# Two quantised chunks per activation, and the next-but-one window's loads issued half a window tail earlier

### What does this kernel compute?

```python
x = layernorm(x + attn(x, K, V))      # gelu(x K^T), scaled by its l2 norm, times V
# feed-forward
h = bit_linear(x, w1)                 # act_quant(x) @ weight_quant(w1).T, 1024 -> 4096
h = depthwise_conv1d(h, conv_w, conv_b)   # 3 taps along the tokens
h = silu(h)
x = layernorm(x + bit_linear(h, w2))  # act_quant(h) @ weight_quant(w2).T, 4096 -> 1024

def act_quant(x):
    scale = 127.0 / clip(max(abs(x), axis=-1), 1e-5)
    return clip(round(x * scale), -128, 127) / scale
```

### Which lines change?

The activation that writes `hq_sb` is emitted for odd chunks only, over two chunks (512 columns) at once. At a window's end, `emit_sprep` and `emit_win_loads` of window w + 2 move from behind the second half's tail to a place directly behind the finals, ahead of the second half's reload of y, and swap their order; in the head of the phase they swap too.

```diff
--- before.py
+++ after.py
@@ -908,12 +908,15 @@
             i32tr[:, i2], hc_buf[:, sl], CQ, None, ALU.add),
             W(st["i32ac"][k % 2], sc.cur("ve")), "ve")
         hc_last[k] = sc.cur("ve")
-        O("scalar", lambda s, sl=sl, i2=i2: s.activation(
-            hq_sb[:, sl], i32tr[:, i2], AF.Identity, bias=m256c[:]),
-            W(lastB["hq"] if k == 0 else None, consts_ok,
-              sc.cur("ve"), sc.cur("ac")), "ac")
-        st["i32ac"][k % 2] = sc.cur("ac")
-        hq_cnt[k] = sc.cur("ac")
+        if k % 2 == 1:
+            O("scalar", lambda s, k=k: s.activation(
+                hq_sb[:, (k - 1) * TW:(k + 1) * TW], i32tr[:],
+                AF.Identity, bias=m256c[:]),
+                W(lastB["hq"] if k == 1 else None, consts_ok,
+                  sc.cur("ve"), sc.cur("ac")), "ac")
+            st["i32ac"][0] = sc.cur("ac")
+            st["i32ac"][1] = sc.cur("ac")
+            hq_cnt[k] = sc.cur("ac")
 
     def emit_mm4_octet(w, ks, hq_cnt, mm4_done):
         for k in ks:
@@ -1032,8 +1035,8 @@
     lastB["S0"] = sc.cur("ve")
     lastB["yqTw0"] = sc.cur("pe")
     if nW > 1:
+        s_oks[1] = emit_sprep(1)
         win_loads[1] = emit_win_loads(1)
-        s_oks[1] = emit_sprep(1)
     st["nxt"] = emit_finals(0)
     sc.mark("w_head")
 
@@ -1064,15 +1067,15 @@
         emit_tail_c0(w, yld, rh2_ok, mm4_done)
         if w + 1 < nW:
             st["nxt"] = emit_finals(w + 1)
+        if w + 2 < nW:
+            s_oks[w + 2] = emit_sprep(w + 2)
+            win_loads[w + 2] = emit_win_loads(w + 2)
         yld = O("sync", lambda s, w=w: s.dma_start(
             out=y_win[:],
             in_=y_sc[TW * w + 128:TW * w + 256, :]),
             W(lastB["ywin"], last["y"]), "qyl", 16)
         emit_tail_c1(w, yld, rh2_ok, mm4_done)
         lastB["hq"] = sc.cur("pe")
-        if w + 2 < nW:
-            win_loads[w + 2] = emit_win_loads(w + 2)
-            s_oks[w + 2] = emit_sprep(w + 2)
         win_loads.pop(w)
         s_oks.pop(w)
```

### What does the profiler show before the change?

How to read it: one execution, slowest core, us unless ns; L and a number is a source line. 1 busy time by engine, 2 the same in 40 slices (tenths; PEclk the granted TensorE clock), 3 DMA queues, 4 the chain that set the end, 5 groups by cost and what they waited for, 6 DMA issues and landing times.

```text
span 4596.5 us, 54076 instructions; the slowest of 8 cores (4583.2 to 4596.5 us)
## 1 busy us (share of the span) xinstructions
PE 2621.9 (57%) x14308; PEld 1456.3 (32%) x14308; DVE 2193.0 (48%) x4783; ACT 1284.2 (28%) x2286; POOL 903.0 (20%) x1329
## 2 busy tenths in 40 slices
PE   3466677677776777535454545455545554545554
PEld 2233344444443444223222223222222222322222
DVE  2355455554555555234444444445444444444546
ACT  0111111111111111133334334333333433433332
POOL 1111100000000000023223223222322322322232
PEclk9788878888888888766666666666666666666667
DMA  6633222222222221220000000000000000000000
GB/s 103 145 99 99 85 65 69 64 61 62 61 62 61 71 77 54 93 86 1 24 23 1 24 24 1 24 24 10 14 24 24 1 24 24 1 24 23 10 15 33
DMA packets 174256, 204.98 MB, mean 45 GB/s; under 512 B 111456, under 2 KB 127872, under 8 KB 172928
## 3 DMA queue, kind: packets, MB, share of 16 engines
q1 hardware_dynamic: 144752, 117.61, 8.4%
q0 software_dynamic: 29200, 83.90, 7.3%
HBM read 159.52 MB, written 58.74 MB: 47 GB/s over the span
## 4 chain that ended last, share of the span: by engine, by line
DVE 34%; PE 26%; ACT 16%; issue 11%; DMA 7%; another core or an unknown queue 2%; DVEq 2%; POOL 1%; ACTq 1%; SPq 0%; POOLq 0%
PE pA L556 10%; DVE ca L798 7%; ACT ca L786 7%; DVE mg L828 5%; PE pB L493 5%; ACT hq_sb L911 4%; PE pA L925 4%; DVE hc_buf L904 4%; DVE i32tr L907 4%; ACT hc_buf L824 2%; DMA wtmp<-w 2%; DVEq L86 2%; DMA kbt<-k 2%; DVE g_sb L506 1%
## 5 line engine op out<-in xcount | busy, mean ns | idle before, releaser
L925 PE MATMUL pA<-W2T,hq_sb 128*128 128x512 bf16 x1024 | 364.2, 534 | 618.4 <-ACT hq_sb L911 597.9
L493 PE MATMUL pB<-xT_sb,KT 128*128 128x256 bf16 x4096 | 589.0, 292 | 159.7 <-ACT g_sb L502 158.7
L809 POOL TENSOR_TENSOR hc_buf<-ca 128x256 f32<-128x256 f32 x512 | 371.9, 726 | 1503.7 <-DVE i32tr L907 1302.8
L769 PE MATMUL pB<-yqTw,W1T 128*128 128x258 bf16 x2816 | 481.5, 332 | 238.1 <-DVE htr L780 238.0
L798 DVE SCALAR_TENSOR_TENSOR ca<-htr,cwb_sb,ca 128x256 f32<-128x256 f32 x512 | 308.3, 602 | 473.4 <-ACT ca L786 473.4
L786 ACT ACTIVATE ca<-htr,cwb_sb 128x256 f32<-128x256 f32 x512 | 307.1, 600 | 676.1 <-DVE htr L780 662.7
L493 PEld LDWEIGHTS pB<-xT_sb,KT 128*128 128x128 bf16 x4096 | 390.4, 104 | 273.0 <-issue 174.2
L556 PE MATMUL pA<-V_sb,g_sb 128*128 128x512 bf16 x2048 | 473.4, 396 | 0.0
L901 POOL TENSOR_TENSOR hc_buf<-hc_buf,S_sb 128x256 f32<-128x256 f32 x512 | 372.3, 727 | 486.2 <-DVE S_sb L884 413.9
L246 POOL DMA_DIRECT2D wtmp<-w x256 | 138.0, 540 | 1579.8 <-DVE wqb L311 1181.5
L769 PEld LDWEIGHTS pB<-yqTw,W1T 128*128 128x128 bf16 x2816 | 310.6, 115 | 399.0 <-issue 312.3
(11 more groups left out here) (118 smaller groups left out, 2392.6 us busy)
## 6 DMA issues: line engine op xcount, KB each, us to landing
wtmp<-w POOLq DMA_DIRECT2D x256, 256.0 KB, 3.3
x_sb<-x SPq DMA_DIRECT2D x16, 1024.0 KB, 7.6
y_sc<-y_sb SPq DMA_DIRECT2D x16, 1024.0 KB, 5.0
y_win<-y_sc SPq DMA_DIRECT2D x32, 512.0 KB, 3.4
out<-y_win SPq DMA_DIRECT2D x32, 512.0 KB, 2.7
kbt<-k POOLq DMA_DIRECT2D x32, 256.0 KB, 4.1
V_sb<-v POOLq DMA_DIRECT2D x1, 8192.0 KB, 58.3
yqT_sc<-yqT_sb SPq DMA_DIRECT2D x32, 256.0 KB, 2.6
```

What stands on the lines that cost most here:

```text
L493: O("tensor", lambda t, ss=ss, j=j, lo=lo, hi=hi: t.matmul(pB[:, lo:hi], KT[:, j * S + 128 * ss: j * S + 128 * (ss + 1)], xT_sb[:, j * TA: ...
L769: r = t.matmul(mp[:, lo:hi], W1T[:, j * H + 128 * hc: j * H + 128 * (hc + 1)], yqTw[wb][:, j * (TW + 2):(j + 1) * (TW + 2)], start=(j == 0 ...
L809: O("gpsimd", lambda g, hc=hc: g.tensor_tensor(hc_buf[:, hc * TW:(hc + 1) * TW], ca[hc % 2][:], ca3[hc % 2][:], ALU.add), W(c2_ok, c3_ok, ...
L925: O("tensor", lambda t, n=n, k=k, is_stop=is_stop: t.matmul(pA[:, 512 * n:512 * n + dw], hq_sb[:, k * TW: k * TW + 128], W2T[:, k * D + dw ...
```

### What were the times without the change?

| what | before |
|---|---|
| runs | 4599.87 and 4727.67 us (median 4663.77) |
| profiled execution | 4598.15 us |
| span of the profile (slowest core, core 4) | 4596.5 us |
| spans of the 8 cores | 4583.2 to 4596.5 us |
| PE / DVE / ACT / POOL busy | 57% / 48% / 28% / 20% |
| chain that ended last, by engine | DVE 34%, PE 26%, ACT 16%, issue 11%, DMA 7% |
| ScalarE `hq_sb` (L911) | 512 instructions, 260.0 us busy |
| window load `yqTw` | 514 KB each, 4.8 us from issue to landing |

### Did it help?

The kernel now needs 1.8% less time.

The changed kernel took 4530.01 us in the median of 12 runs (4520.23 to 4611.05), against 4623.67 us for the kernel before (10 runs, 4596.55 to 4727.67). The ratio of the fast runs is 0.982 with a 95% interval of 0.976 to 0.988: in slow runs the cores of one die show a lower granted clock and the time is up to some 90 us longer, which is why the medians above lie further apart than that. Whether the gain is above 2% these runs do not decide. The profiled executions took 4521.33 us after and 4598.15 us before.

A forecast was written before the change was run, and what follows sets the result against it. In the second phase no engine is full: a VectorE and ScalarE ring, 2.88 us per chunk, stands still between windows. 4600 - 91 (boundaries) + 40 (pairing) = 4549 us; predicted 4550, range 4510 to 4595.

The forecast's parts named there:

- The boundary: Between two token windows: early loads cut the 8.81 us standstill to the 2.29 us preparation, 6.5 us at 14 boundaries, 91 us.
- The feared late reload of y: Second half's reload, behind the window load, makes layer norm wait away the boundary gain: 4650 us; slower by over 2% 0.04.
- The pairing: 512-column activation on odd chunks delays ca and octet-end second matmuls 0.21 us, 16 times in 15 windows; net about 40 us lost.
- The step that failed: Inside the octets: after each pair ca starts 0.21 us later, from 721 against 508 ns activations; 12 x 15 x 0.21 = 38 us.
- The ring in which one chunk follows another: Second phase, within windows: chunks follow one another around VectorE and ScalarE instructions, 2.88 us each.
- The end of the second octet: Among two octet ends per window where the group's activation and reduction hide the pairing's delay, less some 6 us.
- some 110 us of ScalarE busy time: Paired activations remove this ScalarE busy time, which was not on the path.
- the cost: The paired quantisation's net loss inside the windows, about 40 us.
- the large term: The standstill between windows: 6.5 us removed at 14 boundaries, 91 us.

### Why was the prediction right, and which of its terms was wrong?

**The outcome.** The change moves the loads and the scale preparation of the next-but-one window ahead of the second half's layer norm. The standstill from the finals (row maxima and quantisation scales) to the next window's first `htr` (VectorE's scaling, its first instruction on a chunk) fell from 22.00 to 15.54 us at 14 boundaries, 90.4 us, and that is the main cause of the gain. With the loads and the preparation moved but one activation per chunk the standstill was 15.52 us and the span even 14 us below that of the whole change; with the activation paired and nothing moved the kernel was no faster than before (ratio 1.002, 0.998 to 1.006). The forecast had a gain of 51 us; the segments show 76 us.

**The boundary: right in size and in kind.** The prediction took the 8.81 us between the last layer norm and the next `htr`, left the 2.29 us of the preparation standing, and got 6.5 us and 91 us; measured were 6.46 and 90.4. The preparation still takes 2.28 us (2862.50 to 2864.78), now between the finals and the second half's tail. With only the loads issued early and the preparation left at its old place, the standstill was 16.78 us. So 5.2 us are VectorE's wait for loads that the queue had issued behind a store, and 1.2 us are the first matmuls, which stood behind the preparation's matmul in TensorE's order and now run under the tail. The feared late reload of y, behind the 514 KB window load, did not happen: the instruction that needs it starts right after the one before it.

**The pairing: the sign was right, the size wrong by a factor of three.** The forecast was that behind each pair `ca`, and at an octet's end the second matmuls, start 0.21 us later, 16 times in 15 windows, some 40 us net (a pair is an activation over two chunks, an octet eight of a window's 32 chunks). The segments show 15 x 0.44 = 6.6 us in the chunk loops and, for another reason, 5.3 us in the last window, 12 us. The step that failed is the 12 pairs a window inside the octets: forecast 12 x 15 x 0.21 = 38 us, measured 0.004 us per interval, under 1 us. Two things were missed there.

First, the delay is smaller than the difference of the two durations. After a 0.72 us activation the next one starts 0.63 us behind its start, after a 0.51 us one 0.53 us: the delay is 0.10 us, not 0.21. The duration of an instruction is not the time for which it holds back the next one.

Second, `ca` was not alone on the path. The ring in which one chunk follows another was read as one of VectorE and ScalarE instructions, since the chain of waits inside an octet names only these. But VectorE's step of the convolution runs beside GpSimd's multiplication by the scale and ends 0.28 us behind its end, whether it started early (0.62 us long) or late (0.55). The ring that closes at 2.88 us goes through GpSimd: rounding, GpSimd's sum, GpSimd's multiplication, the end of the convolution step, rounding. `ca` had about 0.15 us of slack in it, and the pair's 0.10 us fits in. With GpSimd's multiplication left out, the convolution step took 0.48 us everywhere, the interval fell from 2.89 to 2.76 us, and there the pair cost 0.08 us per interval against 0.004 with it. Leaving the multiplication out also takes away the rounding's semaphore wait for it, but that wait did not come last: with and without the multiplication the rounding starts 0.11 us behind the end of the convolution step. The Trainium skill, in "SBUF — State Buffer", section "Summary: rules for kernel authors", says that when a VectorE instruction with two SBUF inputs and a GpSimd instruction that reads SBUF run concurrently, the second to issue waits until the first has finished. The trace agrees in that the step's end follows the multiplication's; but 0.28 us is less than the 0.48 us that the step takes alone, so some 0.20 us of it pass beside the multiplication. `htr`, which reads one operand from PSUM, stays at 426 to 428 ns beside GpSimd's work.

What is left of the loop's 6.6 us stands at two octet ends of each window, where the second matmuls wait for the last pair: the intervals there went from 11.92 to 12.18 and from 11.86 to 12.02 us. Here the forecast 0.21 us held: over all windows and cores the second matmuls start 3.90 us behind the octet's last `htr` instead of 3.69, and 3.88 instead of 3.67. That is 2 x 15 x 0.21 = 6.3 us. The end of the second octet, which the forecast took as hidden, is at 16.10 us before and after.

One figure beside the sum was also off: the prediction had some 110 us of ScalarE busy time gone, but 512 activations of 508 ns and 256 of 721 ns differ by 75.5 us, and 75.2 were measured.

**The last window, which the prediction did not price.** There is no next window's convolution, so only rounding and activation alternate. With one buffer of two chunks that is read in one piece, VectorE may not write the next pair before the activation has read the last one. Once GpSimd has finished, the timeline of the kernel after shows the wait (0.64 us per pair):

```profile
4476.93 0.29 DVE L907 TENSOR_SCALAR i32tr<-hc_buf 128x256 int32<-128x256 f32 x1
4477.33 0.29 DVE L904 TENSOR_SCALAR hc_buf<-hc_buf 128x256 f32<-128x256 f32 x1
4477.37 0.72 ACT L912 ACTIVATE hq_sb<-i32tr,m256c 128x512 bf16<-128x512 int32 x1 [1.42 <-DVE i32tr L907]
4478.26 0.29 DVE L907 TENSOR_SCALAR i32tr<-hc_buf 128x256 int32<-128x256 f32 x1 [0.64 <-ACT hq_sb L912]
```

and that of the kernel before none:

```profile
4558.67 0.29 DVE L907 TENSOR_SCALAR i32tr<-hc_buf 128x256 int32<-128x256 f32 x1
4559.07 0.29 DVE L904 TENSOR_SCALAR hc_buf<-hc_buf 128x256 f32<-128x256 f32 x1
4559.11 0.51 ACT L911 ACTIVATE hq_sb<-i32tr,m256c 128x256 bf16<-128x256 int32 x1 [0.29 <-DVE i32tr L907]
4559.47 0.29 DVE L907 TENSOR_SCALAR i32tr<-hc_buf 128x256 int32<-128x256 f32 x1
```

Two chunks take 2.13 us after (4476.13 to 4478.26, one activation to the next) and 1.60 us before (twice the 0.80 us from 4558.67 to 4559.47); the last nine of the 16 pairs make the 5.3 us. With single activations and the loads moved, the stretch from the last finals to the end was back at 75.4 us, from 80.7. Halving the number of activations thus joined two halves of a double buffer into one. That a second pair of buffers would give the 5 us back was not tried.

**The sum.** Forecast: 4600 - 91 + 40 = 4549 us. By the segments: -90.4 + 6.6 + 5.3 - 0.4 + 2.5 (first phase, which the change does not touch) = -76.4 us. The result lies below the forecast's middle because the cost was taken too high, and inside the range because the large term was read from the waits that it removes. That the cost came out at 12 us and not at 7 is the last window's, which stood in no term.

### What carries over to other kernels?

At a boundary between stages, read which wait ends last on the engine that starts the next stage, and what stands ahead of that transfer in its queue's program order; a load whose buffer has long been free can hold up the next stage (5.11 us here) only because of the place where it is issued. Fewer and longer instructions on an engine with slack save busy time and no time (75 us of ScalarE here), and they can cost where they join the halves of a double buffer. An instruction whose duration varies from one repetition to the next at equal shape is worth a look: here what it waited for inside its duration, GpSimd's multiplication, stood in no wait of the profile.

### What did the runs show of the hardware that was not expected?

- GpSimd holds up VectorE in the ring without a semaphore between them: the same 256-column instruction with two SBUF operands takes 0.48 us alone and mostly 0.55 to 0.63 us beside GpSimd's multiplication. In the trace of the kernel after, over the eight cores, it ended 0.27 to 0.29 us behind the multiplication in 3168 of the 3242 cases in which the two overlapped. In the last window, where GpSimd multiplies almost without a pause, VectorE's rounding instructions take up to 0.77 us instead of 0.29, and a chunk takes 1.73 us instead of 0.80.
- A ScalarE activation of 0.72 us lets the next one start 0.63 us after its own start, so 0.09 us before its recorded end. Durations here are 508 ns for 256 columns and 722 ns for 512. The Trainium skill, in "ScalarE: Activation LUTs", section "Rules for kernel authors", gives about 0.3 us for an activation plus 0.83 ns per element; that is an estimate of 0.51 and 0.72 us, with which the trace agrees.
